# Retention scores of both halves of the heads in one group of matmuls, items ordered by tile pair

### Which function is being tuned?

```python
q = xpos_apply(q, downscale=False)
k = xpos_apply(k, downscale=True)
...
mask = decay_mask_fn(T, H)
retention = jnp.einsum('bhid,bhjd->bhij', q, k) * dk ** (-0.5)
retention = retention * mask[None]
out = jnp.einsum('bhij,bhjv->bhiv', retention, v)
...
retention_out = out.transpose(0, 2, 1, 3).reshape(B, T, V)
g = retention_out.reshape(B * T, H, dv)
mu = g.mean(axis=-1, keepdims=True)
var = ((g - mu) ** 2).mean(axis=-1, keepdims=True)
normed = ((g - mu) / jnp.sqrt(var + GN_EPS)).reshape(B, T, V)
gated = jax.nn.silu(hidden_states @ w_g + b_g) * normed
proj = gated @ w_p + b_p
```

### What was edited?

The scores of one tile pair are made for both halves of the heads in one group of sixteen matmuls that goes around four row groups, and two score buffers are filled by it. Items are ordered by tile pair instead of by half, a half is evicted after the third and fourth items instead of the second and fourth, and a unit's key transpose and first scores are issued ahead of the last outputs of the unit before. VectorE masks the two items of a pair one after the other. In the coupled stage a semaphore of its own is replaced by the engine's chain semaphore.

```diff
-                    TS(k0[:, :], tg[:, :], k7[:, 0:1], 0.1, ALU.mult, ALU.add).then_inc(k0_ready, 1)
-                    dve.wait_ge(k0_ready, 1)
+                    chain.after(TS(k0[:, :], tg[:, :], k7[:, 0:1], 0.1, ALU.mult, ALU.add))
...
-ITEMS = [(pair, hg) for hg in range(HG) for pair in range(TPU // 2)]
+ITEMS = [(pair, hg) for pair in range(TPU // 2) for hg in range(HG)]
...
-            ev += [("kt", u), ("s", u, 0), ("u", u)]
+            ev += [("kt", u), ("s", u, 0)] * (u == 0) + [("u", u)]
             for i in range(len(ITEMS)):
-                if i + 1 < len(ITEMS):
-                    ev.append(("s", u, i + 1))
+                if i == 1:
+                    ev.append(("s", u, 1))
+                elif i == RI - 1 and u + 1 < UNITS:
+                    ev += [("kt", u + 1), ("s", u + 1, 0)]
                 if u + AHEAD < UNITS:
                     ev += inputs(u + AHEAD)[i]
                 ev.append(("o", u, i))
...
-        s_done = [sem(f"s_done{i}") for i in range(2)]
+        s_done = [[sem(f"s_done{hg}{a}") for a in range(2)] for hg in range(HG)]
...
                 elif e[0] == "s":
-                    n = RI * e[1] + e[2]
-                    for a in range(2):
-                        dve.wait_ge(s_done[a], n + 1)
-                    if n >= 3:
-                        dve.wait_ge(o_mm, n - 2)
-                    nc.vector.tensor_tensor(masked[n % 3][:, :, :, :, :].rearrange("p a t h i -> p (a t h) i"),
-                                            s_bank[n % 2][:, :, :, :, :].rearrange("p a t h i -> p (a t h) i"),
-                                            again(ccol("causal"), 8), ALU.mult).then_inc(masked_ready, 1)
+                    for hg in range(HG):
+                        n = RI * e[1] + HG * e[2] + hg
+                        for a in range(2):
+                            dve.wait_ge(s_done[hg][a], TPU // 2 * e[1] + e[2] + 1)
+                        if n >= 3:
+                            dve.wait_ge(o_mm, n - 2)
+                        nc.vector.tensor_tensor(masked[n % 3][:, :, :, :, :].rearrange("p a t h i -> p (a t h) i"),
+                                                s_bank[n % 2][:, :, :, :, :].rearrange("p a t h i -> p (a t h) i"),
+                                                again(ccol("causal"), 8), ALU.mult).then_inc(masked_ready, 1)
...
-                    act.wait_ge(o_mm, RI * u + (TPU // 2) * (hg + 1))
+                    act.wait_ge(o_mm, RI * u + ITEMS.index((TPU // 2 - 1, hg)) + 1)
...
-                    _, u, i = e
-                    n, (pair, hg) = RI * u + i, ITEMS[i]
-                    if i == 0:
+                    _, u, pair = e
+                    n = RI * u + HG * pair
+                    if pair == 0:
                         pe.wait_ge(qbd_ready, 2 * (u + 1))
...
                     if n >= 2:
-                        pe.wait_ge(masked_ready, n - 1)
+                        pe.wait_ge(masked_ready, n)
                     for t in range(2):
                         at = UT * u + P * (2 * pair + t)
-                        for a in range(2):
-                            rows = slice(64 * hg + 32 * a, 64 * hg + 32 * a + 32)
-                            ins = pe.matmul(s_bank[n % 2][:, a, t, :, :], rot["k"][rows, at:at + P],
-                                            qbd[rows, :, at:at + P], start=True, stop=True)
-                            if t == 1:
-                                ins.then_inc(s_done[a], 1)
+                        for hg in range(HG):
+                            for a in range(2):
+                                rows = slice(64 * hg + 32 * a, 64 * hg + 32 * a + 32)
+                                ins = pe.matmul(s_bank[(n + hg) % 2][:, a, t, :, :], rot["k"][rows, at:at + P],
+                                                qbd[rows, :, at:at + P], start=True, stop=True)
+                                if t == 1:
+                                    ins.then_inc(s_done[hg][a], 1)
```

More of the change, by code:

```diff
@@ L1038, in coupled_stage @@
         glob_act = sem("glob_act")
-        k0_ready = sem("k0_ready")
         a_mm = sem("a_mm")
```

### What did one profiled run look like?

How to read it: one execution, slowest core, us unless ns; L and a number is a source line. 1 busy time by engine, 2 the same in 40 slices (tenths; PEclk the granted TensorE clock), 3 DMA queues, 4 the chain that set the end, 5 groups by cost and what they waited for, 6 DMA issues and landing times. The chain is left out here.

```text
span 475.8 us, 9079 instructions
## 1 busy us (share of the span) xinstructions
PE 405.3 (85%) x3350; PEld 234.2 (49%) x3350; DVE 281.7 (59%) x698; ACT 248.3 (52%) x498; POOL 109.9 (23%) x150
## 2 busy tenths in 40 slices
PE   6758799899999999999689899818999998969991
PEld 5546556555555565565343633314555465653330
DVE  7736656465637476473334648585473666764857
ACT  6314353746656555745466866677413431216664
POOL 8380501916060151500011000002542122100000
PEclk9868889999999999999899999966999999999996
DMA  6896455268775588468211040000000000003003
GB/s 215 258 246 163 137 158 153 67 157 234 196 206 118 137 235 241 113 153 250 82 70 51 0 91 0 0 1 1 0 1 1 0 2 1 2 0 90 0 1 89
DMA packets 36315, 46.67 MB, mean 98 GB/s; under 512 B 4784, under 2 KB 25648, under 8 KB 35696
## 3 DMA queue, kind: packets, MB, share of 16 engines
q1 hardware_dynamic: 35408, 44.52, 34.3%
q10 hardware_dynamic: 864, 1.57, 1.1%
HBM read 25.93 MB, written 18.58 MB: 94 GB/s over the span
## 5 line engine op out<-in xcount | busy, mean ns | idle before, releaser
L771 ACT ACTIVATE a_probs<-a_st 128x512 f32<-128x512 f32 x192 | 102.5, 597 | 51.8 <-PE a_st L820 27.9
L666 DVE TENSOR_REDUCE a_mx<-a_work 128x2 f32<-128x512 f32 x128 | 82.3, 686 | 40.1 <-PE a_work L906 39.9
L906 PE MATMUL a_work<-a_kst,a_qbd 128*128 128x256 f32 x256 | 58.3, 321 | 5.4 <-DMA a_qbd<-scratch_parts 4.2
L587 POOL TENSOR_SCALAR w_rest<-const,a_own_head 128x256 f32<-128x256 f32 x56 | 51.0, 931 | 50.0 <-DVE const L648 27.2
L906 PEld LDWEIGHTS a_work<-a_kst,a_qbd 128*128 128x128 f32 x256 | 44.6, 202 | 29.6 <-issue 13.4
L820 PE MATMUL a_st<-a_qbd,a_kst 128*128 128x512 f32 x128 | 52.5, 430 | 5.2 <-ACT a_probs L771 5.1
L840 PE MATMUL a_pv<-a_probs,a_vx 128*32 128x256 f32 x512 | 41.8, 399 | 0.4 <-ACT a_probs L771 0.4
L597 POOL TENSOR_TENSOR a_o_nrm<-a_o_val,a_o_rec 128x512 f32<-128x512 f32 x7 | 8.9, 1278 | 117.2 <-DMA a_o_rec<-scratch_r 67.6
L824 PE MATMUL a_st<-a_qbd,a_kst 128*128 128x512 f32 x64 | 27.9, 478 | 7.9 <-ACT a_probs L771 5.4
L1527 DVE TENSOR_TENSOR r_masked<-r_s,const 128x1024 f32<-128x1024 f32 x16 | 19.4, 1214 | 17.8 <-PE r_s L1660 17.8
L820 PEld LDWEIGHTS a_st<-a_qbd,a_kst 128*128 128x128 f32 x128 | 23.8, 194 | 11.2 <-ACT a_probs L771 8.4
(11 more groups left out here) (208 smaller groups left out, 735.2 us busy)
## 6 DMA issues: line engine op xcount, KB each, us to landing
a_kst<-scratch_parts SPq DMA_DIRECT2D x16, 512.0 KB, 4.7
a_qbd<-scratch_parts SPq DMA_DIRECT2D x32, 128.0 KB, 4.6
a_qbd<-scratch_parts SPq DMA_DIRECT2D x32, 120.0 KB, 5.7
scratch_parts<-a_khi SPq DMA_DIRECT2D x14, 256.0 KB, 3.2
scratch_parts<-a_qhi SPq DMA_DIRECT2D x14, 256.0 KB, 3.9
scratch_o<-a_o_raw SPq DMA_DIRECT2D x7, 512.0 KB, 3.9
f_xp<-ln_xt SPq DMA_DIRECT2D x4, 512.0 KB, 6.0
scratch_parts<-a_klo SPq DMA_DIRECT2D x7, 256.0 KB, 3.3
```

Of the source, the lines that this page charges most:

```text
L587: ins = nc.gpsimd.tensor_scalar(kbd[:, h, :], k_all[:, at:at + HT], own_head[:, h:h + 1], None, ALU.mult)
L666: nc.vector.tensor_reduce(mx[:, AJ * qt + j:AJ * qt + j + 2, g], bank[:, :].rearrange("p (h k) -> p h k", h=2), AX_X, ALU.max).then_inc(ma ...
L771: nc.scalar.activation(probs[n % 4][:, 512 * half:512 * (half + 1)], st[m % 3][:, :], ACT.Exp, scale=A_SCALE).then_inc(probs_ready, 1)
L906: ins = pe.matmul(bank[:, HT * i:HT * (i + 1)], q[:, g, j + i, at:at + P], k[:, g, HT * b:HT * (b + 1)], start=True, stop=True)
```

### What were the times without the change?

| | |
|---|---|
| time, median of 3 runs | 479.54 us (477.77 to 480.27) |
| the profiled execution | 477.72 us, span 475.8 us |
| TensorE busy | 405.3 us, 85% of the span |
| VectorE busy | 281.7 us, 59% |
| ScalarE busy | 248.3 us, 52% |
| GpSimd busy | 109.9 us, 23% |
| score matmuls of retention (L1660) | 128, 18.1 us busy, 400 ns each |
| masks of retention (L1527) | 16, 19.4 us busy, 1214 ns each |

### What did the forecast say?

TensorE was taken to set retention's pace while projecting inputs, then to alternate with VectorE. Removing 8.5 us of TensorE work less 7.3 us of added idle gave a 1.2 us gain: 478.3 us, range 475.0 to 481.5.

### Did it help?

Slower: a run takes 1.1% more time than it did.

The changed kernel is slower: 486.65 us median of 4 runs (481.90 to 489.67) against 479.90 us, a ratio of 1.0107 with a 95% interval of 1.0058 to 1.0156. Ten more runs of it beside 28 of the kernel before gave 482.65 us against 479.61 us, a ratio of 1.0071 (1.0035 to 1.0108). The ratios leave out single runs that lie more than 1.5% above the fastest of their kernel, so they differ a little from those of the medians. The first profiled execution, 489.67 us, was the longest of its four and lost 3.0 us ahead of the score loop; so the rows of after are those of a later execution of the same kernel (479.95 us, span 478.1 us), which was one of the shorter of its ten.

A forecast was written before the change was run, and what follows sets the result against it.

The forecast's parts named there:

- Sixteen score matmuls on four row groups: Retention's scores: two items in the 1.06 us of one, so eight of sixteen slots go, 8.5 us of TensorE work.
- First unit, 1.4 us idle: Retention's first unit: second input projection waits for the bank that kv frees behind both masks, about 1.4 us idle.
- Second unit, 1.0 us net: Retention's second unit: late reciprocal delays value evictions freeing the spread's banks, next key transpose waits for gated product; 1.0 us net.
- a serial chain: Third and fourth units: projection, x_res sum and statistics, kv, first outputs, variance, second scores, two masks, reciprocal (1.74 us), spread.
- The wait for kv: Third and fourth units: first outputs wait for kv without scores filling the time, about 1.6 us idle against 0.45 before.
- that for the reciprocal: Third and fourth units: the spread waits about 1.8 us for the reciprocal, which comes after two masks.
- the transpose's: Third unit: the next unit's key transpose waits 0.8 us more.
- Net idle of 2.9 and 2.0 us: TensorE idle time added in the third and fourth units, net of the idle already there: 2.9 and 2.0 us.
- The sum over the four units: Idle time given back in retention: 1.4 + 1.0 + 2.9 + 2.0 = 7.3 us.
- The net gain of 1.2 us: Whole kernel: 8.5 us removed less 7.3 us given back, 1.2 us, with nothing behind the retention stage changed.
- The way to a slower kernel: Sixteen matmuls don't overlap four deep, a pair keeps 2.1 us, longer waits stay: about 484 us; slower by over 0.5%: 0.17.
- the pricing of the third and fourth units: Retention's last two units: longer waits for kv, reciprocal and transpose counted as 2.9 and 2.0 us net idle.

### Why was the prediction wrong?

The main cause of the loss is TensorE's clock, which falls where the change leaves TensorE idle between short groups of matmuls. The change takes matmul time out of the third and fourth of retention's four units, where no input projections are left to fill the engine, and lengthens the waits for VectorE there. TensorE then works in short groups with gaps of 1.86, 0.36, 1.59 and 0.88 us in the third unit, and its granted clock, 1.00 in that unit before, falls to 0.50 for some 7 us: 0.82 in the mean of the third unit, 0.89 in the fourth. The score loop takes 74.29 us in place of 71.12. With the three longer gaps filled by matmuls that nothing reads, and the start of the real work not moved by it, the clock stayed at 1.00, the loop took 70.41 us, and the kernel 478.00 us, 0.9967 of the kernel before (0.9933 to 1.0001) where the change alone is at 1.0071 (1.0035 to 1.0108). In these traces the clock thus costs 3.88 us of the loop, and the rest of the change gives 0.71 us. The three gaps were shown to matter together; which of them does, and how much idle time is too much, stays open: with only the first filled, the clock fell as before (loop 74.32 us).

The Trainium skill says it in words: the page "TensorE: Matmul & The Clock Gate", section "A second HAM failure mode: psum-queue depth-cycling", tells of a kernel in which short idle times between groups of matmuls, coming often, make the clock go back and forth between its two levels. The trace here agrees, with a clock of 1.00, 0.50 and 1.00 again within one unit.

Point by point:

- Sixteen score matmuls on four row groups in the time of eight, 1.06 us, so that eight such slots go: right. They are listed at 1.15 us (8 took 1.13), with 1.07 us to the next group.
- First unit, 1.4 us idle because the second input projection waits for the bank that kv frees behind two masks: right, 1.28 us there, and 1.53 us idle in the whole unit (18.46 less 16.93 busy). Second unit, 1.0 us net: too much, 0.45 us (1.45 us idle against 1.00).
- Third and fourth units, a serial chain over the statistics, kv, the second scores, two masks and the reciprocal: right. The wait for kv, put at 1.6 us, was 1.86; that for the reciprocal, put at 1.8, was 1.59; the transpose's, put at 0.8, was 0.88. Net idle of 2.9 and 2.0 us was 3.15 and 2.14 us. The sum over the four units, 7.27 us where 7.3 was forecast, is nearer than its terms: the second unit's error is made up by the others.
- The net gain of 1.2 us: right only at full clock, and smaller, 0.71 us, as the kernel with the gaps filled shows (70.41 us for the loop against 71.12). With 7.27 us of idle time given back, the work removed was thus about 8.0 us and not 8.5.
- The way to a slower kernel, a pair of items that keeps its 2.1 us: wrong. No pair took that long at a clock of 1.00.
- **The step that failed** is the pricing of the third and fourth units: idle time was added to them while each matmul kept the duration that it had in the trace before, at a clock of 1.00. The three longer gaps were named and sized; that they would slow the matmuls between them was not asked, so this term stood at nothing without a reason. The term missing from the sum is 3.88 us in the traces just compared: from 478.3 us it leads to about 482.2 us, and ten later runs of the changed kernel have a median of 482.65. That the two lie so near is partly luck, as the clock's cost differs between executions. The kernel before already fills such waits of TensorE behind the loop, with 16 and 26 matmuls that nothing reads (from 414.71 and 422.52 us); the prediction did not ask whether the new gaps needed the same.

The first four runs of the changed kernel were longer still, with a median of 486.65 us, and the trace of one of them, 489.67 us, shows more of the same. Its loop took 77.09 us, 5.97 more than before, with the fourth unit at a clock of 0.73; behind the loop it lost 2.95 us, with the clock at 0.89 up to the coupled stage (1.00 before) and at 0.61 in the first group of that stage (1.00 before; 3.11 us in place of 1.95). Ahead of the loop it lost 2.98 us: 1.4 us of it in the first coupled stage, whose first group ran at 0.65 (2.97 us in place of 1.96), and 1.5 us earlier, in attention, for which no cause was found. The edit in the coupled stage is not what slows that group, which took 1.96 us in the shorter execution of the same kernel. What decides how long the clock stays down in an execution stays open.

### What carries over to other kernels?

Taking work off TensorE where it waits for another engine can lower its clock: here that cost 3.88 us where the rest of the change gave 0.71. Price such a stretch at both levels of the clock, and read the granted clock of each stretch, not only of the whole run. When gaps between short matmul groups can't be closed by reordering, matmuls that nothing reads can hold the clock, as they did here, and putting them in tests directly whether the clock is the cause. Fusing work into larger groups moves waits as well: here VectorE's two masks in a row delayed everything queued behind them.

### What did the runs show of the hardware?

- No gap of the third unit was longer than 1.86 us, and the granted clock still fell to 0.50 behind them; with the first gap filled down to 0.30 us the longest was 1.59 us, and it fell all the same. In the kernel before, whose third unit has gaps of 0.45 and 1.09 us, the clock stayed at 1.00.
- The same kernel's clock was down for different lengths in different executions: 0.89 in the fourth unit of one (15.90 us), 0.73 in that of another (18.68 us).
- At a granted clock of 0.50 the same groups took about twice as long: sixteen score matmuls 2.09 us against 1.15, a spread 2.08 against 1.13.
- Eight 32-row matmuls of one half of the heads followed by eight of the other half, on other row groups, took 1.16 us, as long as with the halves interleaved (1.15 us). The interleaving was not needed; standing next to each other was enough here. "TensorEngine Tiling (Array Packing)" in the Trainium skill, section "Theoretical Speedup", gives up to four times the speed for a small dimension of at most 32, here the 32 rows of the contraction; the runs agree in so far as sixteen such matmuls take the time in which eight on two row groups went before.
